# Two visits a chunk to ScalarE's own silu and softplus tables, normalisation in the chunk's second half, two dt*x buffers and eight decay slots

## The chip, the cores and the metric

One Trainium2 chip, the program on all 8 of its cores. The time is that of the slowest core, in microseconds on the device; three runs, the median counts. Each core computes stage 0 for all four batch entries, since its output is normalised over the batch, stage 1 for its own entry, and layer 1 for one half of the tokens of that entry.

## What is computed

Layer 0 is a convolution-attention hybrid with a selective state space scan, in two stages; layer 1 is attention with a mixture of experts behind it and is the same in both kernels. One stage of layer 0, for B=4 batch entries of L=4096 tokens, C=128 channels, E=256 inner channels, N=16 states:

```python
xn = leaky_relu(batchnorm(x))                      # over batch and positions
un = layernorm(u) * ln_gamma + ln_beta             # u: tokens of xn
xm, z = un @ W_in                                  # 256 and 256 columns
xm = silu(causal_conv(xm, 4 taps) + conv_b)
dbl = xm @ W_xp                                    # 8 + 16 + 16 columns: R, B, C
dt = softplus(dbl[..., :R] @ W_dt + b_dt)
h_t = exp(dt * A) * h_(t-1) + dt * B_t * xm        # for each of 256 channels x 16 states
y_t = sum over n of h_t * C_t
out = u + (y + Dp * xm) * silu(z) @ W_out
```

## The kernel before

The tokens are cut into chunks of 512: 32 chunks in stage 0, 8 in stage 1, worked one after the other. Channels lie on the 128 partitions, in two halves h=0 and 1. A chunk t runs through n = 0 to 15 (the states). For each n:
- ScalarE writes `exp(dt * A[n])`, the decay, for both halves into a slot of the ring `work` (line 639, `decays`), LEAD indices ahead.
- VectorE multiplies dt*x, which lies in `dtx_banks`, with the row B[n] into `u_banks` (line 783, a pair: both halves in one instruction of 1024 columns) and scans each half (line 802). For n in SPLIT VectorE makes half 0 only (line 779), GpSimd makes half 1 into the ring `up` (line 894, two indices ahead), and ScalarE puts the decay of half 1 into the PSUM bank `u_banks` (line 645, `decay_in_bank`, the in-bank decay), once the scan before it is done; the scan is line 798.
- GpSimd multiplies both halves with the row C[n] into the ring `hc` of three (line 904).
- TensorE adds that to `y_banks` by an identity matmul, two indices later (line 449, `gather`). An f32 matmul is two passes, so a gather shows as four matmuls.

Between these, each engine's program has the other work of three chunks, at the index n that the tables `PE_AT`, `ACT_AT`, `DVE_AT` and `POOL_AT` give: for chunk t+1 the silu of x, the rows `dbl`, the time step, the gate matmuls and silu of z; for t+2 the layer norm and the convolution; for t-1 the end (`gated`, line 810, `finish`, `residual`, `statistics`). All engines run in order. Semaphores, one for each kind of work, are the only thing between them; the SyncE queue loads the rows B and C, spread over partitions, through DRAM (lines 332 and 344).

ScalarE uses one table set for everything, that of exp and ln. So silu is made of exp(-v), ln(1 + .), exp(-.) on ScalarE (lines 553 to 559) and a product on VectorE (line 765 for x, 756 for z). Softplus is relu(v) plus a series in the ratio exp(-|v|) / (2 + exp(-|v|)): seven ScalarE instructions for each half (lines 588 to 613), two on VectorE (747, 750), and ratio and last sum on GpSimd (232, 237).

`skip` (line 442) begins the sum of chunk t in `y_banks` with Dp * xm, and waits until `gated` of t-1 has read them. `step_x` (line 246) is dt*x for chunk t+1 into `dtx`, and `place_dtx` (line 619) copies it into PSUM at the chunk's end.

Of the kernel before, what the change touches and what calls it, by code (L numbers as in the profile page):

```python
# [14 lines left out]
TABLES = "natural_log_exp_and_others"  # L15
SLOPE = 0.01
EPS = 1e-5
WRING = 6
# [4 lines left out]
LEAD = 2  # L23
SPLIT = (3, 4, 7, 8, 10, 11, 12, 13, 15)
# [6 lines left out]
PE_AT = dict(centre=2, skip=2, dbl=3, var=4, step=(5, 7), finish=5, gate=(10, 13), conv=((13, 14), (15, 16)))  # L31
ACT_AT = dict(x_sigmoid=(0, 1), affine=14, rows=4, centred=3, rstd=4, soft_a=(5, 7), soft_e=(5, 8),
              soft_w=(6, 9), squares=(8, 11), z_sigmoid=(10, 13), normed=12, kept=3)
DVE_AT = dict(silu=(1, 2), gated=1, residual=6, series=(9, 12), gate=(11, 14), statistics=7)
POOL_AT = dict(ratio=(7, 9), scale_rows=5, step=(10, 13), step_x=14)
# [3 lines left out]

ATANH = (1.99999967, 0.66676006, 0.39589371, 0.34226697)  # L40
HALF = ATANH[2] / ATANH[3] / 2
SQ_ADD = ATANH[1] / ATANH[3] - HALF ** 2
TOP_ADD = ATANH[0] / ATANH[3]


def hybrid_kernel(nc, x, bn_gamma, bn_beta, ln_gamma, ln_beta, W_in, conv_w, conv_b, W_xp, W_dt, b_dt, A_log, Dp,
# [30 lines left out]
    with ExitStack() as ctx:  # L77
# [3 lines left out]
        def sem(name):  # L81
# [11 lines left out]
        cols = sb("cols", [P, 12])  # L93
        half_sel = sb("half_sel", [P, 2])
        eps_c, one_c, negone_c, two_c, half_c = (cols[:, i:i + 1] for i in range(5))
        lead_c, zero_c, zeros_c = cols[:, 8:9], cols[:, 9:10], cols[:, 9:12]
# [6 lines left out]
            z_ready0 z_ready1 z_exp0 z_exp1 z_ln0 z_ln1 z_sigmoid0 z_sigmoid1 zs_ready0 zs_ready1 conv_ready0  # L103
            conv_ready1 x_exp0 x_exp1 x_ln0 x_ln1 x_sigmoid0 x_sigmoid1 xm_ready0 xm_ready1 dbl_ready rows_ready
            step_ready0 step_ready1 logits_ready logits_copied step_abs0 step_abs1 step_relu0 step_relu1 step_exp0
            step_exp1 step_ln0 step_ln1 step_inverse0 step_inverse1 step_ratio0 step_ratio1 step_square0
            step_square1 step_square20 step_square21 series_mid0 series_mid1 series_done0 series_done1 dt_ready0
# [33 lines left out]
        dtx = sbs("dtx", [P, HALVES, CH])  # L141
# [6 lines left out]
        sg = sbs("sg", [P, HALVES, CH])  # L148
        xp_rows = sbs("xp_rows", [ROWS, CH])
        pa, pq = (sbs(f"sp_{n}", [P, CH]) for n in "aq")  # L150
        pz, pw = yg[:, 0, :], yg[:, 1, :]
        EG = pa
        ps, pr = (sbs(f"sp_{n}", [P, HALVES, CH]) for n in "sr")
# [9 lines left out]
        evec = sbs("evec", [P, 4, STAGES * HALVES])  # L163
        A_s = sbs("A_s", [P, STAGES * HALVES, N])
        Aexp = pq[:, 0:STAGES * HALVES * N].rearrange("p (g n) -> p g n", n=N)
# [62 lines left out]
        def ratio(engine, t, h):  # L228

            engine.wait_ge(S[f"step_inverse{h}"], OPEN + t + 1)  # L230
            engine.wait_ge(S[f"dt_ready{h}"], OPEN + t)
            engine.tensor_tensor(ps[:, h, :], pz[:, :], pw[:, :], ALU.mult).then_inc(S[f"step_ratio{h}"], 1)

        def time_step(engine, t, h):

            engine.wait_ge(S[f"series_done{h}"], OPEN + t + 1)
            engine.tensor_tensor(dt_s[:, t % 2, h, :], ps[:, h, :], pr[:, h, :], ALU.add).then_inc(S[f"dt_ready{h}"], 1)  # L237

        def step_x(engine, t):

            for h in range(HALVES):
                engine.wait_ge(S[f"dt_ready{h}"], OPEN + t + 1)
                engine.wait_ge(S[f"xm_ready{h}"], OPEN + t + 1)
            engine.wait_ge(S["dtx_placed"], OPEN + t)
            engine.wait_ge(S["up_done"], OPEN + t * len(SPLIT))
            engine.tensor_tensor(dtx[:, :, :], dt_s[:, t % 2, :, :], xm[:, t % 2, :, :], ALU.mult).then_inc(S["dtx_ready"], 1)


        with nc.Block() as block:
# [17 lines left out]
            @block.vector  # L267
            def _(dve):
                dve.memset(mean_w[:, :], 1.0 / C).then_inc(filled, 1)
                dve.memset(eps_c, EPS)  # L270
                dve.memset(one_c, 1.0)
                dve.memset(negone_c, -1.0)
                dve.memset(two_c, 2.0)
                dve.memset(half_c, HALF)
                dve.memset(lead_c, math.log(ATANH[3]))
# [13 lines left out]
        with nc.Block() as block:  # L289
# [78 lines left out]
            def _(pe):  # L368
# [3 lines left out]
                def centre(t, read):  # L372

                    pe.wait_ge(S["leaky_done"], OPEN + t + 1)
                    if t not in SECOND:
                        pe.wait_ge(S[read], OPEN + t)
# [7 lines left out]
                def gate(t, h):  # L384

                    if t in FIRST:
                        pe.wait_ge(S["normed_ready"], OPEN + t + 1)
                    else:
                        pe.wait_ge(S[f"series_done{h}"], OPEN + t + 1)
# [3 lines left out]
                def conv(t, h, taps):  # L393

                    if 0 in taps:
# [3 lines left out]
                        else:  # L399
                            pe.wait_ge(S[f"zs_ready{h}"], OPEN + t)  # L400
# [26 lines left out]
                def finish(t, rows):  # L427

                    pe.wait_ge(S["y_done"], OPEN + (t + 1) * HALVES)
                    pe.wait_ge(S["rows_ready"], OPEN + rows)  # L430
# [22 lines left out]
                def ssm(s, q):  # L453
                    t = T0[s] + q
                    mid, norm = q + 1 < COUNT[s], q + 2 < COUNT[s]
                    normed = t + 2 + norm
                    for k in range(N):
                        if q and mid and k + N == AT["conv"][1][1]:
                            conv(t + 1, 1, HALF_TAPS[1])
                        if norm and k == AT["centre"]:  # L460
                            centre(t + 2, "xm_ready0")
                        if k == AT["skip"]:
                            skip(t)
                        if mid and k == AT["dbl"]:
                            dbl(t + 1)
                        if norm and k == AT["var"]:
                            var(t + 2)
                        if mid and k in AT["step"]:
                            step(t + 1, AT["step"].index(k), t, normed)
                        if q and k == AT["finish"]:  # L470
                            finish(t - 1, t + 1 + mid)
                        if mid and k in AT["gate"]:
                            gate(t + 1, AT["gate"].index(k))
# [8 lines left out]
                for s in range(STAGES):  # L482
                    t0 = T0[s]
                    centre(t0, "zs_ready0")
# [5 lines left out]
                    for h in range(HALVES):  # L490
                        gate(t0, h)
                    dbl(t0)
                    for h in range(HALVES):
                        step(t0, h, t0, t0 + 1)
                    centre(t0 + 1, None)
# [11 lines left out]
            def _(act):  # L507
# [41 lines left out]
                def sigmoid(t, h, source, ready, e, l, g, bias):  # L549

                    act.wait_ge(S[ready], OPEN + t + 1)
                    if bias is None:
                        go(EG[:, :], source[:, :], ACT.Exp, scale=-1.0).then_inc(S[e], 1)  # L553
                    else:
                        go(EG[:, :], source[:, :], ACT.Exp, bias=bias, scale=-1.0).then_inc(S[e], 1)
                    act.wait_ge(S[e], OPEN + t + 1)
                    go(EG[:, :], EG[:, :], ACT.Ln, bias=one_c).then_inc(S[l], 1)  # L557
                    act.wait_ge(S[l], OPEN + t + 1)
                    go(sg[:, h, :], EG[:, :], ACT.Exp, scale=-1.0).then_inc(S[g], 1)

                def z_sigmoid(t, h):

                    act.wait_ge(S[f"xm_ready{h}"], OPEN + t + 1)
                    act.wait_ge(S["z_sigmoid0" if h else "x_sigmoid1" if t in FIRST else "step_inverse1"], OPEN + t + 1)
                    sigmoid(t, h, gate_bank(t, h), f"z_ready{h}", f"z_exp{h}", f"z_ln{h}", f"z_sigmoid{h}", None)

                def x_sigmoid(t, h):

                    act.wait_ge(S[f"zs_ready{h}"], OPEN + t)
                    act.wait_ge(S["x_sigmoid0" if h else "z_sigmoid1"], OPEN + t + h)  # L570
                    if t in SECOND:
                        act.wait_ge(S["step_inverse1"], OPEN + t)
                    sigmoid(t, h, prep[h], f"conv_ready{h}", f"x_exp{h}", f"x_ln{h}", f"x_sigmoid{h}", channel_col(3, t, h))
# [955 lines left out]
```

## Time and profile before

| | us |
|---|---|
| median of three runs (lowest, highest) | 2988.3 (2980.96, 2991.06) |
| the profiled execution: its time, the span of its slowest core | 2988.92, 2986.8 |
| VectorE busy | 2699.8 (90%) |
| TensorE busy | 2437.7 (82%) |
| GpSimd busy | 2269.3 (76%) |
| ScalarE busy | 1932.0 (65%) |
| the part behind 2700: TensorE busy 267.84 of 287.00, granted clock | 0.96 |

The profile shows one execution on the slowest core. Busy is the sum of instruction times with overlaps counted once. The granted clock is the mean of what the chip gave TensorE in a stretch, 1.00 being 2.4 GHz.

### The profile page before, as it was taken

To read this page: it belongs to the slowest core of one execution; us is meant where nothing else is said; L and a number is where in the kernel's file an instruction comes from. 1 tells how busy PE (TensorE), PEld (TensorE's weight loads), DVE (VectorE), ACT (ScalarE), POOL (GpSimd) and SP (SyncE) were. 2 spreads that over 40 slices of the span, in tenths; PEclk is the share of its full clock that TensorE was granted. 3 is DMA by queue.
4 is the path that set the end of the run, shared out by engine and by line. 5 is a ranking of instruction groups with operands and counts; after the bars stand their busy time and mean duration, and the time that the engine had idled before them with its cause. 6 is when DMAs were issued, how large, how long until landed. Compare 5 with 4: busy or idle time off the path is not lost. (4 is left out here: it accounts for less than half of the span.)

```text
span 2986.8 us, 23638 instructions; the slowest of 8 cores (2977.6 to 2986.8 us)
## 1 busy us (share of the span) xinstructions
PE 2437.7 (82%) x5089; PEld 952.4 (32%) x5089; DVE 2699.8 (90%) x2874; ACT 1932.0 (65%) x3342; POOL 2269.3 (76%) x1248
## 2 busy tenths in 40 slices
PE   2899788887888888887888878875798877699999
PEld 0333333333333333332333333321233332254442
DVE  4999999999999999999999999995899999857765
ACT  3766777676766767676776767753766776366651
POOL 0888999899998999899998999984698999810000
PEclk9877999999999989999999999998778999999999
DMA  6766766667666676666666676662776676300000
GB/s 154 167 143 141 165 152 152 150 146 166 152 155 146 150 168 148 152 152 154 156 155 153 143 165 152 152 150 56 183 161 153 144 166 155 92 1 0 1 1 14
DMA packets 84223, 393.39 MB, mean 132 GB/s; under 512 B 18520, under 2 KB 21232, under 8 KB 42480
## 3 DMA queue, kind: packets, MB, share of 16 engines
q1 hardware_dynamic: 84080, 391.89, 57.4%
q14 instruction: 102, 0.84, 0.1%
q8 instruction: 41, 0.67, 0.1%
HBM read 348.87 MB, written 42.99 MB: 131 GB/s over the span
## 5 line engine op out<-in xcount | busy, mean ns | idle before, releaser
L904 POOL TENSOR_TENSOR hc<-work,bc_ring 128x1024 f32<-128x1024 f32 x640 | 1506.7, 2361 | 224.2 <-DVE work L802 106.6
L449 PE MATMUL y_banks<-hc,ident 128*128 128x512 f32 x2560 | 1285.6, 638 | 137.0 <-POOL hc L904 136.9
L802 DVE TENSOR_TENSOR_SCAN work<-work,kept,u_banks 128x512 f32<-128x512 f32 x805 | 1003.8, 1272 | 19.8
L449 PEld LDWEIGHTS y_banks<-hc,ident 128*128 128x128 f32 x2560 | 506.4, 204 | 886.1 <-issue 603.5
L639 ACT ACTIVATE work<-dt_s,A_s 128x512 f32<-128x512 f32 x920 | 624.3, 707 | 1.8 <-DVE dt_s L237 1.2
L645 ACT ACTIVATE u_banks<-dt_s,A_s 128x512 f32<-128x512 f32 x360 | 247.9, 689 | 546.5 <-DVE work L802 467.6
L894 POOL TENSOR_TENSOR up<-dtx,bc_ring 128x512 f32<-128x512 f32 x360 | 459.5, 1276 | 0.0
L798 DVE TENSOR_TENSOR_SCAN work<-u_banks,kept,up 128x512 f32<-128x512 f32 x315 | 396.5, 1259 | 0.0
L783 DVE TENSOR_TENSOR u_banks<-dtx_banks,bc_ring 128x1024 f32<-128x1024 f32 x280 | 344.8, 1231 | 24.3 <-ACT dtx_banks L619 7.3
L402 PE MATMUL prep_banks<-un,w_cv 128*128 128x512 f32 x640 | 318.7, 625 | 20.9 <-ACT un L546 20.9
L390 PE MATMUL prep_banks<-un,w_z 128*128 128x512 f32 x152 | 108.9, 806 | 182.3 <-DVE sp_s L750 182.3
L779 DVE TENSOR_TENSOR u_banks<-dtx_banks,bc_ring 128x512 f32<-128x512 f32 x360 | 246.7, 685 | 0.0
L402 PEld LDWEIGHTS prep_banks<-un,w_cv 128*128 128x128 f32 x640 | 128.5, 201 | 192.5 <-issue 175.0
L1295 ACT ACTIVATE e<-t0s,nk 128x512 f32<-128x512 f32 x128 | 91.9, 721 | 94.2 <-DVE t0s L1355 93.2
L377 PE MATMUL prep_banks<-X,centre_w 128*128 128x512 f32 x76 | 52.4, 779 | 115.0 <-DVE xm L765 71.8
L802 DVE TENSOR_TENSOR_SCAN work<-work,cols,u_banks 128x512 f32<-128x512 f32 x115 | 143.4, 1272 | 2.8
L226 POOL TENSOR_TENSOR ln<-ln 128x512 f32<-128x512 f32 x38 | 48.3, 1271 | 121.8 <-ACT ln L540 121.8
L442 PE MATMUL y_banks<-xm,D_diag 128*128 128x512 f32 x160 | 110.9, 832 | 15.1 <-DVE yg L810 15.0
L553 ACT ACTIVATE sp_a<-prep_banks 128x512 f32<-128x512 f32 x76 | 45.4, 597 | 117.5 <-PE prep_banks L390 117.5
L557 ACT ACTIVATE sp_a<-sp_a,cols 128x512 f32<-128x512 f32 x160 | 115.5, 722 | 5.2
L424 PE MATMUL prep_banks<-xp_rows,w_dt 8*128 8x512 f32 x152 | 87.4, 655 | 31.5 <-DVE X L815 31.5
L390 PEld LDWEIGHTS prep_banks<-un,w_z 128*128 128x128 f32 x152 | 27.2, 223 | 249.7 <-DVE sp_s L750 248.6
(224 smaller groups left out, 2843.8 us busy)
## 6 DMA issues: line engine op xcount, KB each, us to landing
bc_ring<-bc_rows_dram SPq DMA_DIRECT2D x320, 1024.0 KB, 8.4
bc_rows_dram<-xp_rows SPq DMA_DIRECT2D x40, 1024.0 KB, 13.0
X<-in_x_dram SPq DMA_DIRECT2D x5, 2048.0 KB, 17.6
work<-in_L_conv_conv_w_dram SPq DMA_DIRECT2D x2, 512.0 KB
out_dram<-X SPq DMA_DIRECT2D x4, 256.0 KB, 2.2
ew<-in_L_ffn_expert_w_dram SPq DMA_DIRECT2D x1, 512.0 KB
work<-in_L_conv_W_in_dram SPq DMA_DIRECT2D x2, 128.0 KB
w_z<-in_L_conv_W_in_dram SPq DMA_DIRECT2D x2, 128.0 KB
```

Of the source, the lines that this page charges most:

```text
L390: mm(gate_bank(t, h)[:, :], w_z[:, h * P:(h + 1) * P], un[:, t % 2, HIST:HIST + CH], start=True, stop=True).then_inc(S[f"z_ready{h}"], 1)
L402: last = mm(prep[h][:, :], w_cv[:, k, h * P:(h + 1) * P], un[:, t % 2, k:k + CH], start=k == 0, stop=k == TAPS - 1)
L449: last = mm(psum_y[h][:, :], ident[:, :], hc[:, (t * N + n) % HRING, h, :], start=False, stop=n == N - 1)
L557: go(EG[:, :], EG[:, :], ACT.Ln, bias=one_c).then_inc(S[l], 1)
L639: go(work[:, g % WRING, h, :], dt_s[:, t % 2, h, :], ACT.Exp, scale=A_s[:, stage_of(t) * HALVES + h, n:n + 1]).then_inc(S["decay_ready"], 1)
L645: go(psum_u[1][:, :], dt_s[:, t % 2, 1, :], ACT.Exp, scale=A_s[:, stage_of(t) * HALVES + 1, n:n + 1]).then_inc(S["decay_banked"], 1)
L779: dve.tensor_tensor(psum_u[0][:, :], psum_dtx[0][:, :], bc_row(g, 0), ALU.mult).then_inc(S["inputs_done"], 1)
L783: dve.tensor_tensor(u_banks[:, :, :], dtx_banks[:, :, :], row, ALU.mult).then_inc(S["inputs_done"], 1)
L798: dve.tensor_tensor_scan(slot, psum_u[1][:, :], up[:, i % UP_SLOTS, :], first, ALU.mult, ALU.add).then_inc(S["scan_done"], 1)
L802: dve.tensor_tensor_scan(slot, slot, psum_u[h][:, :], first, ALU.mult, ALU.add).then_inc(S["scan_done"], 1)
L894: TT(up[:, i % UP_SLOTS, :], dtx[:, 1, :], bc_row(g, 0), ALU.mult).then_inc(S["up_done"], 1)
L904: TT(hc[:, g % HRING, :, :], work[:, g % WRING, :, :], bc_row(g, 1).rearrange("p (o c) -> p o c", o=1).to_broadcast([P, HALVES, CH]), ALU. ...
```

## The change

Silu and softplus become single ScalarE instructions of the table sets that hold them. In each chunk ScalarE goes to the silu set at n=1 (two silu of x, two of z) and to the softplus set at n=6 (two), and back to the set of exp and ln each time: four table loads a chunk. The products, the series, the ratio and the last sum on VectorE and GpSimd go, and their semaphores and buffers. The z matmuls move from n=10 and 13 to n=2 and 3, behind `skip`; the rows `dbl` then wait for the silu of z, since both use a bank of `prep`. The time-step matmuls stand together at n=5. The layer norm of t+2 (`centre`, `var`, `centred`, `rstd`, `scale_rows`) moves from n=2 to 5 to n=8 to 10, residual and statistics to n=9 and 10. `dtx` has two buffers, and `step_x` moves from n=14 to n=9. The ring `work` has eight slots instead of six, decays are made three indices ahead instead of two, and ten indices instead of nine are split.

```diff
-WRING = 6
+WRING = 8
-LEAD = 2
-SPLIT = (3, 4, 7, 8, 10, 11, 12, 13, 15)
+LEAD = 3
+SPLIT = (4, 5, 6, 9, 10, 11, 12, 13, 14, 15)
...
-DVE_AT = dict(silu=(1, 2), gated=1, residual=6, series=(9, 12), gate=(11, 14), statistics=7)
-POOL_AT = dict(ratio=(7, 9), scale_rows=5, step=(10, 13), step_x=14)
+DVE_AT = dict(gated=1, residual=9, statistics=10)
+POOL_AT = dict(scale_rows=10, step_x=9)
...
-            engine.wait_ge(S["dtx_placed"], OPEN + t)
-            engine.wait_ge(S["up_done"], OPEN + t * len(SPLIT))
-            engine.tensor_tensor(dtx[:, :, :], dt_s[:, t % 2, :, :], xm[:, t % 2, :, :], ALU.mult).then_inc(S["dtx_ready"], 1)
+            if t >= 2:
+                engine.wait_ge(S["dtx_placed"], OPEN + t - 1)
+                engine.wait_ge(S["up_done"], OPEN + (t - 1) * len(SPLIT))
+            engine.tensor_tensor(dtx[:, t % 2, :, :], dt_s[:, t % 2, :, :], xm[:, t % 2, :, :],
+                                 ALU.mult).then_inc(S["dtx_ready"], 1)
...
+                    if t not in FIRST:
+                        pe.wait_ge(S["zs_ready1"], OPEN + t + 1)
                     for h in range(HALVES):
                         last = mm(rows_bank(t)[0:ROWS, :], w_xp[:, h, :], xm[:, t % 2, h, :],
...
+                def z_silu(t, h):
+
+                    act.wait_ge(S[f"z_ready{h}"], OPEN + t + 1)
+                    if t >= 2:
+                        act.wait_ge(S["y_done"], OPEN + (t - 1) * HALVES)
+                    go(zs[:, t % 2, h, :], gate_bank(t, h)[:, :], ACT.Silu).then_inc(S[f"zs_ready{h}"], 1)
+
+                def silu(t):
+
+                    act.preload_act_table_set(SILU_TABLES)
+                    for h in range(HALVES):
+                        x_silu(t, h)
+                    for h in range(HALVES):
+                        z_silu(t, h)
+
+                def softplus(t):
+
+                    act.preload_act_table_set(SOFTPLUS_TABLES)
+                    for h in range(HALVES):
+                        act.wait_ge(S[f"step_ready{h}"], OPEN + t + 1)
+                        go(dt_s[:, t % 2, h, :], step_bank(t, h)[:, :], ACT.Softplus,
+                           bias=channel_col(1, t, h)).then_inc(S[f"dt_ready{h}"], 1)
...
+                        if mid and n == AT["silu"]:
+                            silu(t + 1)
+                            act.preload_act_table_set(TABLES)
...
+                        if mid and n == AT["softplus"]:
+                            softplus(t + 1)
+                            act.preload_act_table_set(TABLES)
```

The order of ScalarE's program at the start of a chunk, from `place_dtx` to the copy of the rows, before (`sg` takes the sigmoid of x, `xp_rows` the rows):

```order
L619 COPY dtx_banks<-dtx 128x1024
L639 ACTIVATE work<-dt_s,A_s 128x512 x2
L555 ACTIVATE sp_a<-prep_banks,evec 128x512
L557 ACTIVATE sp_a<-sp_a,cols 128x512
L559 ACTIVATE sg<-sp_a 128x512
L639 ACTIVATE work<-dt_s,A_s 128x512
L625 COPY kept<-work 128x4
```

and the same place in the changed kernel:

```order
L567 COPY dtx_banks<-dtx 128x1024
L587 ACTIVATE work<-dt_s,A_s 128x512 x3
L573 COPY kept<-work 128x4
L540 ACT_TABLE_LOAD
L529 ACTIVATE xm<-prep_banks,evec 128x512 x2
L536 ACTIVATE zs<-prep_banks 128x512 x2
L614 ACT_TABLE_LOAD
L587 ACTIVATE work<-dt_s,A_s 128x512 x2
L573 COPY kept<-work 128x4
L593 ACTIVATE u_banks<-dt_s,A_s 128x512
L587 ACTIVATE work<-dt_s,A_s 128x512 x2
L561 COPY xp_rows<-prep_banks 40x512
```

Decays (into `work`) stood between the two silu of x before; now the whole visit, with the silu of z, stands between two groups of them. The order of TensorE's program around `skip` (`y_banks<-xm,D_diag`), before:

```order
L402 MATMUL prep_banks<-un,w_cv 128x512 x2
L449 MATMUL y_banks<-hc,ident 128x512 x4
L377 MATMUL prep_banks<-X,centre_w 128x512
L442 MATMUL y_banks<-xm,D_diag 128x512 x2
L449 MATMUL y_banks<-hc,ident 128x512 x2
L412 MATMUL prep_banks<-xm,w_xp 40x512 x2
```

and now (`w_z` is the weight of z, `w_xp` that of the rows; here a matmul counts once, in the trace it shows as two):

```order
L377 MATMUL prep_banks<-un,w_cv 128x512 x2
L423 MATMUL y_banks<-hc,ident 128x512 x4
L416 MATMUL y_banks<-xm,D_diag 128x512 x2
L364 MATMUL prep_banks<-un,w_z 128x512
L423 MATMUL y_banks<-hc,ident 128x512 x2
L364 MATMUL prep_banks<-un,w_z 128x512
L423 MATMUL y_banks<-hc,ident 128x512 x2
L389 MATMUL prep_banks<-xm,w_xp 40x512 x2
```

The centring matmul has left this place, and the two z matmuls have come in behind `skip`, with a gather between them. GpSimd's program from the chunk's middle on, now (`up` of n=9 to 15, the product `hc` of n=7 to 13):

```order
L788 TENSOR_TENSOR up<-dtx,bc_ring 128x512
L798 TENSOR_TENSOR hc<-work,bc_ring 128x1024
L788 TENSOR_TENSOR up<-dtx,bc_ring 128x512
L223 TENSOR_TENSOR dtx<-dt_s,xm 128x1024
L798 TENSOR_TENSOR hc<-work,bc_ring 128x1024
L213 TENSOR_TENSOR ln<-ln 128x512
L788 TENSOR_TENSOR up<-dtx,bc_ring 128x512
L798 TENSOR_TENSOR hc<-work,bc_ring 128x1024
```

`step_x` (into `dtx`) and the row scaling (`ln`) stand together at n=9 and 10, where before `step_x` stood at n=14 and the scaling at n=5.

## Rows read from the trace of the kernel before

**Rows 1.** The page's first line.

```profile
span 2986.8 us, 23638 instructions; the slowest of 8 cores (2977.6 to 2986.8 us)
```

**Rows 2.** Windows of one chunk: length, busy of each engine, clock, DMA share, GB/s.

```profile
204.10:265.80 61.70, 56.08 (x99) 21.04 (x98) 59.29 (x59) 41.69 (x73) 55.20 (x31) 0.78 0.64 148
1006.20:1067.90 61.70, 51.64 (x105) 20.20 (x105) 60.62 (x61) 43.12 (x76) 56.73 (x32) 0.92 0.68 153
2171.70:2233.40 61.70, 56.55 (x102) 21.25 (x101) 59.19 (x59) 42.29 (x75) 55.69 (x31) 0.80 0.69 155
```

**Rows 3.** Timeline of VectorE, the `gated` of four chunks: start, duration.

```profile
149.05 1.29 DVE L810 TENSOR_TENSOR yg<-zs,y_banks 128x512 f32<-128x512 f32 x2 [0.16 <-PE y_banks L449]
212.29 1.28 DVE L810 TENSOR_TENSOR yg<-zs,y_banks 128x512 f32<-128x512 f32 x2 [1.49 <-PE y_banks L449]
277.19 1.28 DVE L810 TENSOR_TENSOR yg<-zs,y_banks 128x512 f32<-128x512 f32 x2 [3.15 <-PE y_banks L449]
338.89 1.28 DVE L810 TENSOR_TENSOR yg<-zs,y_banks 128x512 f32<-128x512 f32 x2
```

**Rows 4.** Groups of VectorE: silu, gate and series instructions.

```profile
L765 DVE SCALAR_TENSOR_TENSOR xm<-prep_banks,evec,sg 128x512 f32<-128x512 f32 x80 | 58.1, 727 | 24.4 <-ACT sg L559 24.4
L750 DVE SCALAR_TENSOR_TENSOR sp_s<-prep_banks,sp_s 128x512 f32<-128x512 f32 x76 | 52.6, 692 | 2.6
L747 DVE SCALAR_TENSOR_TENSOR prep_banks<-prep_banks,sp_q 128x512 f32<-128x512 f32 x76 | 51.2, 674 | 0.0
L756 DVE TENSOR_TENSOR zs<-sg,prep_banks 128x512 f32<-128x512 f32 x76 | 50.3, 662 | 0.0
```

**Rows 5.** Timeline of VectorE in a steady chunk.

```profile
1009.16 1.23 DVE L783 TENSOR_TENSOR u_banks<-dtx_banks,bc_ring 128x1024 f32<-128x1024 f32 x1
...
1012.92 1.23 DVE L783 TENSOR_TENSOR u_banks<-dtx_banks,bc_ring 128x1024 f32<-128x1024 f32 x1
...
1017.19 1.28 DVE L810 TENSOR_TENSOR yg<-zs,y_banks 128x512 f32<-128x512 f32 x2
1018.39 1.23 DVE L783 TENSOR_TENSOR u_banks<-dtx_banks,bc_ring 128x1024 f32<-128x1024 f32 x1
...
1022.66 0.69 DVE L779 TENSOR_TENSOR u_banks<-dtx_banks,bc_ring 128x512 f32<-128x512 f32 x1
...
1025.75 0.67 DVE L779 TENSOR_TENSOR u_banks<-dtx_banks,bc_ring 128x512 f32<-128x512 f32 x1
...
1028.95 1.23 DVE L783 TENSOR_TENSOR u_banks<-dtx_banks,bc_ring 128x1024 f32<-128x1024 f32 x1
```

**Rows 6.** Groups of GpSimd: the product with C and the split input.

```profile
L904 POOL TENSOR_TENSOR hc<-work,bc_ring 128x1024 f32<-128x1024 f32 x640 | 1506.7, 2361 | 224.2 <-DVE work L802 106.6 <-DVE work L798 85.8 <-PE y_banks L449 27.3
L894 POOL TENSOR_TENSOR up<-dtx,bc_ring 128x512 f32<-128x512 f32 x360 | 459.5, 1276 | 0.0
```

**Rows 7.** Timeline of TensorE at low clock (first row) and later.

```profile
203.67 2.28 PE L449 MATMUL y_banks<-hc,ident 128*128 128x512 f32 x4
...
1061.14 1.88 PE L402 MATMUL prep_banks<-un,w_cv 128*128 128x512 f32 x4
1062.86 1.88 PE L449 MATMUL y_banks<-hc,ident 128*128 128x512 f32 x4
```

**Rows 8.** Groups of ScalarE: decays, the first step of z's silu, the table load.

```profile
L639 ACT ACTIVATE work<-dt_s,A_s 128x512 f32<-128x512 f32 x920 | 624.3, 707 | 1.8 <-DVE dt_s L237 1.2
L553 ACT ACTIVATE sp_a<-prep_banks 128x512 f32<-128x512 f32 x76 | 45.4, 597 | 117.5 <-PE prep_banks L390 117.5
L283 ACT ACT_TABLE_LOAD x1 | 1.3, 1283 | 0.7 <-PEq L1509 0.7
```

**Rows 9.** Timeline at the first stage's start: the row loads, the first input.

```profile
68.61 30.63 SPq L344 DMA_DIRECT2D bc_ring<-bc_rows_dram  x6
...
80.71 1.23 DVE L783 TENSOR_TENSOR u_banks<-dtx_banks,bc_ring 128x1024 f32<-128x1024 f32 x1 [1.56 <-ACT dtx_banks L619]
```

**Rows 10.** The page's DMA issues: KB each, us to landing.

```profile
bc_ring<-bc_rows_dram SPq DMA_DIRECT2D x320, 1024.0 KB, 8.4
```

More of the change, by code:

```diff
@@ L15 @@
 TABLES = "natural_log_exp_and_others"
+SILU_TABLES, SOFTPLUS_TABLES = "silu_and_others", "softplus"
 SLOPE = 0.01
 EPS = 1e-5
-WRING = 6
+WRING = 8
 GROUP = 2
@@ L683, in ssm @@
                             normed(t + 2)
-                        if mid and n in AT["z_sigmoid"]:
-                            z_sigmoid(t + 1, AT["z_sigmoid"].index(n))
                         if q + 3 < COUNT[s] and n == AT["affine"]:
@@ L712, in _ @@
                     normed(t0)
-                    for h in range(HALVES):
-                        x_sigmoid(t0, h)
-                    z_sigmoid(t0, 0)
-                    rows(t0)
-                    z_sigmoid(t0, 1)
-                    soft_a(t0, 0)
-                    soft_e(t0, 0)
-                    soft_w(t0, 0)
+                    silu(t0)
                     centred(t0 + 1)
                     square(t0 + 1)
-                    squares(t0, 0)
-                    soft_a(t0, 1)
-                    soft_e(t0, 1)
-                    soft_w(t0, 1)
+                    rows(t0)
+                    softplus(t0)
+                    act.preload_act_table_set(TABLES)
                     rstd(t0 + 1)
-                    squares(t0, 1)
+                    decays(t0, 0)
+                    place_dtx(t0)
+                    for n in range(1, LEAD):
+                        decays(t0, n)
                     carry(t0 + 1, 1)
                     normed(t0 + 1)
-                    for n in range(LEAD):
-                        decays(t0, n)
-                    place_dtx(t0)
                     for q in range(COUNT[s]):
@@ L827, in ssm @@
                         scans(t, q, n)
-                        if mid and n in AT["silu"]:
-                            silu(t + 1, AT["silu"].index(n))
                         if q and n == AT["gated"]:
                             gated(t - 1)
-                        if mid and n in AT["gate"]:
-                            gate(t + 1, AT["gate"].index(n))
-                        if mid and n in AT["series"]:
-                            series(t + 1, AT["series"].index(n))
                         if q and n == AT["residual"]:
@@ L864, in _ @@
                     scale_rows(dve, t0)
-                    for h in range(HALVES):
-                        silu(t0, h)
-                    for h in range(HALVES):
-                        gate(t0, h)
-                    for h in range(HALVES):
-                        ratio(dve, t0, h)
-                        series(t0, h)
-                        time_step(dve, t0, h)
                     step_x(dve, t0)
```

179 lines of the change are left out of this document (41 added, 138 removed).

## Prediction

> **What bounds the kernel now.** I read the busy shares first, then windows of one chunk each. The span is 2986.8 us [rows 1]. In a chunk of the steady part VectorE is busy 60.62 of 61.7 us, and where a row starts while the one before still drains the overlap counts once, so that is nearly all of it; GpSimd is busy 56.7, TensorE 51.6, ScalarE only 43.1 [rows 2]. The 40 chunks of the two stages make 40 x 61.7 = 2468 us; what lies behind them (attention, feed-forward) is not touched. `gated` follows `gated` by 61.7 us (277.19 to 338.89). Where TensorE's granted clock is 0.78 to 0.80 [rows 2], the interval is 64.9 (212.29 to 277.19), and VectorE sat idle for TensorE's last sum ahead of three of them, 0.16, 1.49 and 3.15 us [rows 3]. So a chunk is VectorE's own work in order, and what comes late for it is a sum of TensorE at low clock.
>
> **What VectorE loses.** The two silu products, two gate products and four series steps of a chunk take 727, 662, 674 and 692 ns [rows 4]: 2 x 2.755 = 5.5 us by durations, some 5.1 by spacing, as neighbours overlap. An index n with a pair input takes 3.76 us from start to start (1009.16 to 1012.92), 3.63 where something independent follows (1012.92 to 1017.19 is 4.27, less 0.64 for a silu product between); a split index takes 3.09, and 3.20 ahead of a pair (1025.75 to 1028.95) [rows 5]. The new chunk by these spacings, split indices 4, 5, 6 and 9 to 15: n=0 to 3 with the two `gated` (1.20 [rows 5]) 3.76 + 3.63 + 1.20 + 3.76 + 3.63 = 16.0; n=4 to 6 2 x 3.09 + 3.2 = 9.4; n=7 and 8 7.4; n=9 to 15 6 x 3.09 + 3.3 = 21.8; residual and statistics, of the gate product's size, 2 x 0.6 = 1.2. Sum **55.8 us** against 61.7.
>
> **Does GpSimd keep up?** It loses two ratios and two time steps and gains one `up`: 16 x 2.31 + 10 x 1.23 + 1.23 + 2.31 = 52.8 us (durations 2361 and 1276 ns [rows 6] less an overlap of 0.05). It is no bound over a chunk, but over n=9 to 15 it needs 3.54 an index against 3.09. Take 0 as the end of a chunk's last scan. With `step_x` (2.31) now ahead of n=9's product and the row scaling (1.23) ahead of n=10's, GpSimd starts the product of n=8 at -23.0, ends that of n=12 at -2.9, the `up` of n=15 at -1.7 and the last product at 5.2. VectorE needs that `up` at -1.4 (its last index starts at -3.3; input and first scan are 1.9): 0.3 us to spare. I take no stall here; it costs what it is late by.
>
> **The silu visit, on which the sum hangs.** ScalarE now does, in program order, three decays' exponentials, a load, two silu of x, two of z, the load back, and only then the decays of n=5 and 6 and the in-bank decay of n=4. The z matmuls have moved behind `skip`, which waits for `gated`. TensorE adds the product of n=13 once GpSimd has it, at 0.6, then does half a convolution, then n=14 and 15, each four matmuls at a spacing of 1.72 (1061.14 to 1062.86 [rows 7]): with the end of the last 7.7. VectorE wants to start `gated` at 7.5, so it waits 0.2 to 0.3 and ends it at 9.1. `skip` is 1.8 to 10.9, z for half 0 two matmuls, 0.9, one gather 1.7, z for half 1 0.9 and its tail: 14.5. Silu of it 0.6 (597 ns from a PSUM bank without a bias), the load back 1.28 [rows 8]: 16.4. Two exponentials of 0.62 (707 ns [rows 8] less overlap), a state copy, the in-bank decay: ready at 18.4. VectorE needs it at 16.4 + 1.9 = 18.3. Stall 0.1 to 0.2. So the first load, hidden in the wait for z, costs nothing, and the second nearly nothing, but the cover is used up: each further 1 us between `gated` and the end of that load is 1 us a chunk. The cover is LEAD 3 and the eight slots: with LEAD 2 VectorE would have to stop one index, three microseconds, sooner.
>
> **The softplus visit** stands at n=6, behind an in-bank decay that may start at 22.7: that decay and one exponential 1.2, load 1.3, two softplus 1.3, load 1.3, two exponentials 1.2, centring and squares 1.2: 30.2. The in-bank decay of n=9, next on ScalarE, can't begin before 33.3. Hidden, with 3 us of cover. No row shows a silu or softplus of ScalarE; nearest are the exponential's 597 to 707 ns [rows 8], and I take 0.6 to 0.7; with 0.8 the visits grow by 0.1 to 0.4 and the sum by 4 us a tenth on the last silu.
>
> The price of a switch in mid-stream is unknown too: the one load in this trace, 1283 ns, stands at the very start with no work ahead of it [rows 8]. Below: 1.28 with the next instruction right behind. Above: the engine runs dry first and fills again, which I bound by twice the row, 2.6. I take 1.28, the row itself. The Trainium skill ("ScalarE: Activation LUTs", section "What ACT_TABLE_LOAD costs") says that each switch to another set also has a DRAIN of about 1380 ns, some 2.66 us in all; an estimate by that page makes the stall of the silu visit 1.5 us a chunk instead of 0.15 and the time some 52 us more. The trace's only load can't tell.
>
> **Sum.** Steady chunk 55.8 + 0.3 + 0.2 = 56.3: gain 5.4. 38 chunks prepare another one; about six of them (three from 142 us on, three at the second stage's start) lie where the clock is low [rows 2]. There four matmuls take 2.28 instead of 1.88 [rows 7], 2.1 of spacing: four convolution halves and the gathers from n=11 on fall behind GpSimd, the last sum comes at 11.2 instead of 7.7, `gated` waits 3.7, and the silu visit ends another 1.2 too late: 61 us. Before, such a chunk took (338.89 - 149.05) / 3 = 63.3 [rows 3]; gain 2.3. The last chunk of each stage gains only 0.8, by its tenth split index. At a stage's start the series chain goes, but the row store and load stay: rows are ready some 0.4 us earlier, so the load is issued at 68.2 instead of 68.61 [rows 9] and lands 8.4 later [rows 10], at 76.6, where the first input now stands at 80.71 [rows 9]: 4 us, and I add 0.5 for the shorter work behind it.
> 32 x 5.4 + 6 x 2.3 + 2 x 0.8 + 2 x 4.5 = 172.8 + 13.8 + 1.6 + 9.0 = 197.2. Span 2789.6. The profiled execution took 2988.9 us, 2.1 above its span and 0.6 above the median of the three runs: 2789.6 + 2.1 - 0.6 = 2791, given as **2790 us**.
>
> **Rivals.**
> A (forecast), 0.47: as above, own range 2765 (no stall but at low clock) to 2830 (another 1.1 us a chunk).
> B, 0.30: a switch costs about twice the load, or the visit ends 1 to 2 us late for another reason. 38 x 1.3 = 49 on top, **2840**, up to 2895. For it: no cover is left there. Against: no row shows more than the load.
> C, 0.08: TensorE's low clock spreads, as its busy share in a chunk rises from 51.6 / 61.7 = 84% to 51.6 / 56.3 = 92%. With every chunk at 61 the gain is 32 x 0.7 + 13.8 + 10.6 = 47: **2940**; with half of them, 2865. Against: in the attention part of the table above TensorE is busier and its clock is 0.96.
> D, slower, 0.06: the sets are fetched anew at each switch and come as late as a DMA lands, 8.4 us [rows 10]. The silu visit's end is 7.1 late; the softplus visit's two loads 14.2 less 3 of cover: 18 us a chunk, 38 x 18 - 197 = +487, **3480**. It decides from a load of 4.1 us on, where both visits lose (4.1 - 1.3) + (5.6 - 3) = 5.4, the gain. Against: 1283 ns at the start, while the DMAs of X were being issued. Another 0.04 for a loss by other ways, as an `up` of n=15 that is late in each chunk.
> E, 0.03: within 0.3% (9 us, about what a measurement of this kernel can tell from no change), by a stall of just 5.4. The last 0.02: below 2762.
> Range: A, B and the milder half of C, 2762 to 2915. Faster 0.87, same 0.03, slower 0.10.
>
> **What would show it.** `gated` to `gated` 56 to 57 us; no silu, gate and series rows on VectorE; 240 pair and 400 single inputs instead of 280 and 360; 159 table loads, and behind each whether ScalarE's next instruction starts at once (A), a microsecond later (B) or much later (D). VectorE's waits in a steady chunk should be two: `gated` for TensorE (0.3), and the h=1 scan of n=4 for the in-bank decay (0.2). The softplus visit is hidden if VectorE never waits for the decay of n=9; a wait of VectorE for `up` shows the 0.3 us of margin gone. The granted clock by chunk tells C. I am wrong if the chain `gated`, `skip`, z, silu, load is longer than I walked it; likeliest by a `skip` at half clock behind TensorE's wait for `gated`, 0.8 to 1.7 us a chunk.

## The result, and the profile after

The changed kernel takes 2833 us. Two of its four timed runs gave 2832.02 and 2833.38 us; in the other two the cores of one die ran at a lower granted clock (0.88 to 0.90 against 0.92) and the times were 2896 and 2917 us, which are left out here. The ratio to the kernel before is 0.9485 (95% interval 0.9468 to 0.9502): 154 us faster. Forecast were 2790 us, that is 197 us faster, in a range of 2762 to 2915. VectorE's saving and the price of the table loads held; a fifth of the gain stayed away, and one wait took more than that.

The page's first line, and a window of one chunk (columns as in [rows 2]):

```profile
span 2831.5 us, 22034 instructions; the slowest of 8 cores (2822.0 to 2831.5 us)
```

```profile
1005.48:1063.51 58.03, 50.47 (x106) 20.03 (x105) 55.21 (x53) 35.90 (x60) 53.10 (x29) 0.91 0.70 163
```

VectorE has 55.21 us of work in 58.03 now, against 60.62 in 61.7 in [rows 2]: the work fell by 5.4 us a chunk, the chunk only by 3.7. Most of what stands between is in VectorE's waits. First those of 25 steady chunks (400 to 1900 us; us in total, times, longest), then `gated` of two chunks in a row, which answer to [rows 3]:

```profile
DVE yg L718 <- PE y_banks L423: 43.9, 25, 1.9
DVE work L706 <- ACT u_banks L593: 5.6, 25, 0.2
```

```profile
1014.69 1.28 DVE L718 TENSOR_TENSOR yg<-zs,y_banks 128x512 f32<-128x512 f32 x2 [1.74 <-PE y_banks L423]
...
1072.69 1.29 DVE L718 TENSOR_TENSOR yg<-zs,y_banks 128x512 f32<-128x512 f32 x2 [1.79 <-PE y_banks L423]
```

They are exactly the two waits that the prediction named. The second has the size given (0.2). The first is 1.75 us on average instead of 0.3, and it stands in every chunk. The silu visit on ScalarE's timeline:

```profile
1007.13 1.28 ACT L540 ACT_TABLE_LOAD   x1
1008.43 0.69 ACT L529 ACTIVATE xm<-prep_banks,evec 128x512 f32<-128x512 f32 x1
1011.26 0.69 ACT L529 ACTIVATE xm<-prep_banks,evec 128x512 f32<-128x512 f32 x1 [2.14 <-PE prep_banks L377]
1018.91 0.60 ACT L536 ACTIVATE zs<-prep_banks 128x512 f32<-128x512 f32 x1 [6.96 <-PE prep_banks L364]
1021.49 0.60 ACT L536 ACTIVATE zs<-prep_banks 128x512 f32<-128x512 f32 x1 [1.98 <-PE prep_banks L364]
1022.10 1.28 ACT L614 ACT_TABLE_LOAD   x1
1023.40 1.33 ACT L587 ACTIVATE work<-dt_s,A_s 128x512 f32<-128x512 f32 x2
```

The load back starts as the last silu ends and ScalarE's next instruction as the load ends, 1.30 us in all. So a switch in mid-stream costs the load alone, and the drain of some 1380 ns more that the Trainium skill ("ScalarE: Activation LUTs", "What ACT_TABLE_LOAD costs") gives does not show here; by an estimate from that page the second wait would have been 1.5, and it was 0.2. Silu takes 597 to 687 ns, softplus 684: the exponential's price. The softplus visit (1031.19 to 1035.05) delays nothing: the in-bank decay of n=9 waits 2.14 us for its scan.

Where the sum came late, TensorE's timeline tells. The rows from the gather of n=9 on, the next gathers and convolution halves, and the next chunk's `skip` (`y_banks<-xm,D_diag`):

```profile
1048.89 2.71 PE L423 MATMUL y_banks<-hc,ident 128*128 128x512 f32 x4 [3.86 <-POOL hc L798]
1053.64 3.56 PE L423 MATMUL y_banks<-hc,ident 128*128 128x512 f32 x4 [2.05 <-POOL hc L798]
1057.04 1.88 PE L377 MATMUL prep_banks<-un,w_cv 128*128 128x512 f32 x4
1058.76 1.88 PE L423 MATMUL y_banks<-hc,ident 128*128 128x512 f32 x4
1060.47 1.88 PE L377 MATMUL prep_banks<-un,w_cv 128*128 128x512 f32 x4
...
1074.03 1.98 PE L416 MATMUL y_banks<-xm,D_diag 128*128 128x512 f32 x4 [1.38 <-DVE yg L718]
```

TensorE idles 3.86 us ahead of the gather of n=9 and 2.05 ahead of that of n=10, as GpSimd makes `step_x` and the row scaling there; and four matmuls that take 1.88 us otherwise take 3.56. The granted clock is 0.53 from 1053.64 to 1057.04 us, about the level of 1.2 GHz, and 1.00 from there to 1072 us. Behind it four convolution halves and the gathers of n=11 to 15 follow without a gap until `gated`. I had walked that chain with 1.72 for each, and with no lost time ahead of it. How much of the 1.75 us is the clock's, the second experiment tells: 1.2. `skip` itself, which I had feared for, runs at full clock (1.98 us) behind its 1.38 of idle time.

### The profile page after: what moved, and what is told of

It reads as the page before. It is cut to its first block and busy times, and to the rows that moved or that the text cites. A ratio compares the mean times of both kernels' runs of the same rounds, so it can differ in the third digit from the quotient of the medians.

```text
span 2831.5 us, 22034 instructions; the slowest of 8 cores (2822.0 to 2831.5 us)
## 1 busy us (share of the span) xinstructions
PE 2397.1 (85%) x5089; PEld 954.5 (34%) x5089; DVE 2475.0 (87%) x2542; ACT 1636.7 (58%) x2699; POOL 2131.8 (75%) x1136
## 5 line engine op out<-in xcount | busy, mean ns | idle before, releaser
L798 POOL TENSOR_TENSOR hc<-work,bc_ring 128x1024 f32<-128x1024 f32 x640 | 1500.6, 2355 | 220.1 <-DVE work L710 155.3
L423 PE MATMUL y_banks<-hc,ident 128*128 128x512 f32 x2560 | 1363.6, 668 | 266.7 <-POOL hc L798 266.0
L788 POOL TENSOR_TENSOR up<-dtx,bc_ring 128x512 f32<-128x512 f32 x400 | 508.9, 1272 | 0.9 <-DMA bc_ring<-bc_rows_dram 0.9
L706 DVE TENSOR_TENSOR_SCAN work<-u_banks,kept,up 128x512 f32<-128x512 f32 x350 | 441.9, 1263 | 10.0 <-ACT u_banks L593 7.6
L691 DVE TENSOR_TENSOR u_banks<-dtx_banks,bc_ring 128x1024 f32<-128x1024 f32 x240 | 295.5, 1231 | 36.2 <-DMA bc_ring<-bc_rows_dram 22.6
L536 ACT ACTIVATE zs<-prep_banks 128x512 f32<-128x512 f32 x76 | 45.4, 597 | 329.7 <-PE prep_banks L364 329.7
L416 PE MATMUL y_banks<-xm,D_diag 128*128 128x512 f32 x160 | 79.1, 617 | 53.9 <-DVE yg L718 53.9
L529 ACT ACTIVATE xm<-prep_banks,evec 128x512 f32<-128x512 f32 x80 | 55.0, 687 | 109.5 <-PE prep_banks L377 109.1
L718 DVE TENSOR_TENSOR yg<-zs,y_banks 128x512 f32<-128x512 f32 x80 | 51.3, 683 | 75.0 <-PE y_banks L423 75.0
L1118 PE MATMUL y_banks<-QTs,KTs 128*128 128x512 f32 x176 | 91.9, 608 | 10.1 <-DVE t0s L1245 9.2
L1245 DVE TENSOR_TENSOR t0s<-y_banks,nq 128x512 f32<-128x512 f32 x88 | 60.3, 689 | 35.5 <-PE y_banks L1118 34.9
L223 POOL TENSOR_TENSOR dtx<-dt_s,xm 128x1024 f32<-128x1024 f32 x38 | 89.5, 2355 | 0.0
```

What stands on the lines that cost most here:

```text
L423: last = mm(psum_y[h][:, :], ident[:, :], hc[:, (t * N + n) % HRING, h, :], start=False, stop=n == N - 1)
L691: dve.tensor_tensor(u_banks[:, :, :], dtx_banks[:, :, :], row, ALU.mult).then_inc(S["inputs_done"], 1)
L706: dve.tensor_tensor_scan(slot, psum_u[1][:, :], up[:, i % UP_SLOTS, :], first, ALU.mult, ALU.add).then_inc(S["scan_done"], 1)
L788: TT(up[:, i % UP_SLOTS, :], dtx[:, t % 2, 1, :], bc_row(g, 0), ALU.mult).then_inc(S["up_done"], 1)
L798: TT(hc[:, g % HRING, :, :], work[:, g % WRING, :, :], bc_row(g, 1).rearrange("p (o c) -> p o c", o=1).to_broadcast([P, HALVES, CH]), ALU. ...
L1118: mm(bank[k % 3][:, :], KTs[:, k * P:(k + 1) * P], part(QTs, c), start=True, stop=True).then_inc(S["scores_ready"], 1)
```

## The experiments

**Theory H**: the 1.75 us ahead of `gated` come from TensorE's clock after idle time, with no slack behind. **Rival P**: GpSimd's last products are late and TensorE only follows. **Rival Q**: it is the amount of work that TensorE has between n=12 and `gated`. **Rival B**: the table sets hold ScalarE up. Intervals are `gated` to `gated` in the steady part. Except where a core is named they are of the slowest core. A span is of one profiled execution.

### The convolution one index earlier

```diff
-PE_AT = dict(..., conv=((13, 14), (15, 16)))
+PE_AT = dict(..., conv=((12, 13), (14, 15)))
-ACT_AT = dict(..., normed=12, ...)
+ACT_AT = dict(..., normed=11, ...)
```

> Changed kernel with the four convolution halves one index earlier on TensorE (12 to 15 instead of 13 to 16) and the normalised tile on ScalarE at n=11 instead of 12. Theory H (the 1.74 us that VectorE waits ahead of `gated` in each chunk come from TensorE: it idles 3.9 and 2.1 us ahead of the gathers of n=9 and 10, does the latter at half clock, 3.4 us instead of 1.7, and then has no idle time left until `gated`): a convolution half now fills the idle time, the last sum comes 1.7 us or more earlier, `gated` to `gated` falls from 58.03 to 56.2 us, the span by 38 x 1.8 = 68 us to about 2763. Rival P (GpSimd's products of n=13 to 15 are late, TensorE only follows them): no change, 58.0. Rival B (the switches of the table sets hold ScalarE up): the wait turns up as a longer one for the in-bank decay of n=4, interval still 57.5 or more.

Measured: ratio to the kernel before 0.9286 (0.9158 to 0.9414), span 2765.8, interval 56.30. No wait ahead of `gated` is left; in 24 chunks this is all:

```profile
DVE work L706 <- ACT u_banks L593: 5.3, 24, 0.2
```

P and B are out as the cause of the 1.75 us: neither GpSimd's work nor the loads were touched. The half clock is still there, but it has moved:

```profile
1017.40 3.78 PE L423 MATMUL y_banks<-hc,ident 128*128 128x512 f32 x4 [3.87 <-POOL hc L798]
1020.98 3.06 PE L377 MATMUL prep_banks<-un,w_cv 128*128 128x512 f32 x4
1023.88 1.88 PE L423 MATMUL y_banks<-hc,ident 128*128 128x512 f32 x4
```

The slow gather is now that of n=9 (first row), and part of the convolution half behind it is slow too. The gather of n=10 (third row) runs at full clock, and three convolution halves follow it instead of four. Both its clock and the amount of work behind it have changed, so this run alone can't tell H from Q.

### More work for TensorE in its idle time

```diff
+FILL = {11: 4, 12: 2}
...
+                        if q and k in FILL:
+                            pe.wait_ge(S["resid_done"], OPEN + t)
+                            for _ in range(FILL[k]):
+                                mm(bank_b[:, :], centre_w[:, :], tile(t), start=True, stop=True)
```

> Changed kernel with six more matmuls of 128x512 a chunk on TensorE (centring weights times a tile, into the bank that the residual has just left, the result is not used): four ahead of the gather of n=9, two ahead of that of n=10, 5.2 us of work in the places where TensorE idles 3.9 and 2.1 us; nothing else changes. Theory H: the gather of n=10 runs at full clock (1.9 instead of 3.6 us in the timeline), `gated` comes 1.5 us earlier although TensorE has more to do, interval 56.4 to 56.8, span about 2780. Rival Q (it is only TensorE's amount of work between n=12 and `gated`, not its clock): no gain, 58.0 or a little more, as the matmuls delay the gathers by up to 0.5 us. Rival P: 58.0.

Measured: span 2787.6, 44 us less than the changed kernel (2831.5) with 228 matmuls more (456 in the trace's count of two passes each). Interval 56.83. TensorE's timeline in the same place, line 452 being the added work:

```profile
1024.10 3.60 PE L452 MATMUL prep_banks<-X,centre_w 128*128 128x512 f32 x8
1028.13 1.98 PE L424 MATMUL y_banks<-hc,ident 128*128 128x512 f32 x4 [0.44 <-POOL hc L803]
1029.95 1.88 PE L452 MATMUL prep_banks<-X,centre_w 128*128 128x512 f32 x4
1032.89 1.98 PE L424 MATMUL y_banks<-hc,ident 128*128 128x512 f32 x4 [1.06 <-POOL hc L803]
1034.71 1.88 PE L378 MATMUL prep_banks<-un,w_cv 128*128 128x512 f32 x4
```

The gather of n=10 takes 1.98 instead of 3.56, and the wait ahead of `gated` 0.52 instead of 1.74. H is shown for 1.2 of the 1.74 us: the same program with more to do on the engine that was late is faster, because the engine isn't idle. The 0.5 left are not the clock's, nor a delay by the added matmuls, since both gathers behind them still wait for GpSimd (0.44 and 1.06). From n=11 on each gather starts as GpSimd ends its product, 3.54 us apart. For n=12, the product and its gather:

```profile
1037.56 2.37 POOL L803 TENSOR_TENSOR hc<-work,bc_ring 128x1024 f32<-128x1024 f32 x1
1039.98 1.98 PE L424 MATMUL y_banks<-hc,ident 128*128 128x512 f32 x4
```

The product of n=13 ends 0.9 us behind the chunk's last scan, where the prediction had 0.6. That is the prediction's own path at full clock, and a small share of rival P: 0.5 us instead of the 0.2 to 0.3 forecast.

### What a table load costs, where it shows and where not

At the visit's end, behind the silu of z, one more load (softplus's set, then back):

```diff
                             silu(t + 1)
+                            act.preload_act_table_set(SOFTPLUS_TABLES)
                             act.preload_act_table_set(TABLES)
```

> Changed kernel with one more table load a chunk behind the silu of z (softplus's set, then that of exp and ln), at the end of the silu visit. If a switch costs its 1.28 us and the cover of the visit is used up, as predicted (VectorE waits 0.17 us for the in-bank decay of n=4): that wait grows to 1.4 to 1.5, the interval from 58.03 to 59.3, the span by 37 x 1.28 = 47 us to about 2879. If a switch costs 2.66 in this place: 98 us more. If there is other cover: less than 20 us more.

Measured: the granted clock of cores 4 to 7 was lower in this execution (median 0.904, against 0.917 on cores 0 to 3), so I read core 1. Its span is 2867.7 us, 40 more than the same core of the changed kernel (2827.3), and the chunk shown has an interval of 59.15. VectorE's wait for the in-bank decay of n=4 there:

```profile
1044.77 1.28 DVE L707 TENSOR_TENSOR_SCAN work<-u_banks,cols,up 128x512 f32<-128x512 f32 x1 [1.47 <-ACT u_banks L593]
```

0.17 + 1.28 = 1.45: the whole load shows, and no drain. The rest of the 47 us expected went into the other wait, which is 1.58 us on average here (39.4 us in 25 chunks) instead of 1.75; I have not followed why. And at the visit's head:

```diff
+                    act.preload_act_table_set(SOFTPLUS_TABLES)
                     act.preload_act_table_set(SILU_TABLES)
```

> Changed kernel with one more table load a chunk at the head of the silu visit (softplus's set, then silu's), ahead of the silu of x. The load is 1.28 us in a place where ScalarE later waits 7.0 us for the first z matmul: no cost, span within 8 us of 2831. If ScalarE itself bounded the visit: 1.28 x 38 = 49 us more.

Measured: span 2831.4 against 2831.5, no cost. The two loads stand at 1007.01 and 1008.30, the silu of z still waits 6.96 us for its matmul. So of the two loads of the silu visit only the one behind the silu of z can be seen in the time. Those of the softplus visit were not doubled; behind them ScalarE still waits 2.14 us for a scan.

### Decays two ahead instead of three

```diff
-LEAD = 3
+LEAD = 2
```

> Changed kernel with LEAD 2 instead of 3 (eight slots as before): decays are made two indices ahead. Prediction's step: the silu visit then starves VectorE one index sooner. ScalarE has the decays of n=0 to 3 ahead of the visit instead of n=0 to 4, and makes that of n=4 first behind it, so the scan of half 0 of n=4 waits as well as the in-bank decay; by the timeline the visit's end is at 1023.4 and half 0 of n=4 would be there at 1024.0, where VectorE wants it at 1024.0, so the wait is small: 0.5 to 1.2 us a chunk, 20 to 45 us more. If the sentence of the prediction (one index, three microseconds, sooner) is right in full: 3 us a chunk, 114 us more.

Measured: span 2830.6, no cost; the 20 to 45 us expected were too much as well. VectorE's wait moves from the in-bank decay to the decay of half 0 of n=4:

```profile
DVE yg L718 <- PE y_banks L423: 40.3, 23, 1.8
DVE work L710 <- ACT work L587: 6.8, 23, 0.3
```

So the prediction's sentence that LEAD 2 would stop VectorE 3 us sooner is refuted. At n=1 ScalarE makes the decays of n + LEAD = 3 ahead of the visit with LEAD 2, and that of n=4 comes first after the visit, 0.6 us behind its end, just when it is wanted. I had counted an index twice. Eight slots with LEAD 2 were run, six were not.

### `step_x` back at n=14

```diff
-POOL_AT = dict(scale_rows=10, step_x=9)
+POOL_AT = dict(scale_rows=10, step_x=14)
```

> Changed kernel with `step_x` of the next chunk back at n=14 on GpSimd (9 in the change; the two buffers stay but are no longer needed by this order). GpSimd then makes dt*x from -1.7 to 0.6 around the chunk's end, ScalarE copies it until 1.7, and VectorE's first input waits 1.6 us for it. Theory H adds: the products of n=9 to 13 come 2.3 us earlier, TensorE does not idle long enough ahead of the gather of n=10 to drop its clock, and `gated` no longer waits. Sum 55.8 + 1.6 + 0.2 = 57.6 against 58.03: span 10 to 20 us less than the change. Without H's part (the clock has nothing to do with step_x): 55.8 + 1.6 + 0.2 + 0.2 to 1.7, up to 59.3, span 50 us more.

Measured: span 2869.9, 38 us more than the change; intervals of 58.1 in some chunks and of 59.6 to 59.8 in others, 59.0 on average. VectorE's waits in 23 chunks:

```profile
DVE u_banks L691 <- ACT dtx_banks L567: 49.4, 23, 2.2
DVE work L706 <- ACT u_banks L593: 22.1, 21, 1.9
```

The first input waits 2.2 us for `place_dtx` where 1.6 were worked out, the wait ahead of `gated` is gone, and up to 1.9 us come back at the in-bank decay of n=4. TensorE shows why. The gather of n=10 runs at half clock in 17 of 23 chunks, behind the same 2.77 us of idle time each. That costs nothing: `gated` comes 2.2 us later here, and by the last gather TensorE has caught up and waits 0.2 to 0.3 us for GpSimd. What costs is the `skip` (L416), which now stands behind 3.2 us of idle time. Two chunks, each with VectorE's scan behind the in-bank decay:

```profile
950.03 1.98 PE L423 MATMUL y_banks<-hc,ident 128*128 128x512 f32 x4 [2.77 <-POOL hc L798]
972.76 3.46 PE L416 MATMUL y_banks<-xm,D_diag 128*128 128x512 f32 x4 [3.19 <-DVE yg L718]
983.69 1.28 DVE L706 TENSOR_TENSOR_SCAN work<-u_banks,kept,up 128x512 f32<-128x512 f32 x1 [1.70 <-ACT u_banks L593]
...
1009.59 3.53 PE L423 MATMUL y_banks<-hc,ident 128*128 128x512 f32 x4 [2.77 <-POOL hc L798]
1032.33 1.98 PE L416 MATMUL y_banks<-xm,D_diag 128*128 128x512 f32 x4 [3.17 <-DVE yg L718]
1041.74 1.28 DVE L706 TENSOR_TENSOR_SCAN work<-u_banks,cols,up 128x512 f32<-128x512 f32 x1 [0.17 <-ACT u_banks L593]
```

`skip` and the matmuls of z behind it are slow in 13 of the 23 chunks, and those are the long ones. This is the error that the prediction feared for the change (a `skip` at half clock, 0.8 to 1.7 us); it came in this order of work, not in that one. So two `dtx` buffers with the early `step_x` are worth 1.0 us a chunk on balance. The expectation's first number (57.6) was wrong, since I had the clock drop gone for good.

### Nine split indices

```diff
-SPLIT = (4, 5, 6, 9, 10, 11, 12, 13, 14, 15)
+SPLIT = (4, 5, 9, 10, 11, 12, 13, 14, 15)
```

> Changed kernel with nine split indices instead of ten (n=6 a pair again), all else as changed. The tenth split is worth 3.76 - 3.09 = 0.67 us of VectorE a chunk by the spacings, less 0 to 0.1 of a boundary: interval 58.6, span 23 to 27 us more than the change. If VectorE is no longer the bound (GpSimd or TensorE is, through the wait ahead of `gated`): no cost, or a gain, since GpSimd has 1.23 us less to do.

Measured: span 2851.3, 20 us more. But not by 0.6 in each chunk: most intervals are 58.17, some 60.2 to 60.8. VectorE's busy time is 55.8 us a window instead of 55.2, the 0.6 expected. The rest is H again. In a chunk of 58.17 one gather runs at half clock, that of n=9, and `gated` waits 0.52, as with the added matmuls; in one of 60.25 both do, and it waits 2.6:

```profile
762.98 3.78 PE L423 MATMUL y_banks<-hc,ident 128*128 128x512 f32 x4 [3.26 <-POOL hc L798]
767.72 3.78 PE L423 MATMUL y_banks<-hc,ident 128*128 128x512 f32 x4 [0.97 <-POOL hc L798]
```

The second of them has only 0.97 us of idle time ahead of it, but the gather before it was at half clock already. VectorE also waits 0.79 for the in-bank decay of n=4, where the change has 0.17. ScalarE's rows show the reason: n=6 is a pair again, so three decays stand between the load and the in-bank decay instead of two, 0.62 us more.

```profile
1032.91 1.95 ACT L587 ACTIVATE work<-dt_s,A_s 128x512 f32<-128x512 f32 x3
```

In a chunk of 58.17 the sum is 58.03 + 0.67 + 0.62 - 1.22 = 58.1: the tenth split saves time on two engines, and the change gives that back to TensorE's clock in each chunk.

### The version that is faster than both

The early convolution, and both z matmuls ahead of the gather of n=0:

```diff
-PE_AT = dict(skip=2, gate=(2, 3), ...
+PE_AT = dict(skip=2, gate=(2, 2), ...
-                        if mid and k in AT["gate"]:
-                            gate(t + 1, AT["gate"].index(k))
+                        for h in range(HALVES):
+                            if mid and k == AT["gate"][h]:
+                                gate(t + 1, h)
```

> As e1_conv_early (convolution halves at 12 to 15, normalised tile at n=11), and both z matmuls at index 2 on TensorE, ahead of the gather of n=0 instead of around it. In e1 VectorE's one wait left is 0.22 us a chunk for the in-bank decay of n=4, behind the silu visit. If the chain `gated`, `skip`, z, silu, load sets it: z of half 1 comes 1.7 us earlier, the wait goes, the interval is 55.9 instead of 56.1 or so, 8 us less than e1. If something else holds ScalarE there: no difference.

Measured: ratio to the kernel before 0.9194 (0.9046 to 0.9342), three of its five runs took 2755.47 to 2757.18 us, span 2753.6, 12 us less than with the early convolution alone. Interval 55.95, and from 400 to 1750 us VectorE waits for nothing. This is 0.15 above the prediction's 55.8: the sum of VectorE's spacings was right, and VectorE is the bound again.

### Eleven split indices

To that, n=8 is split too, once with `step_x` at n=9 and once at n=7.

```diff
-SPLIT = (4, 5, 6, 9, 10, 11, 12, 13, 14, 15)
+SPLIT = (4, 5, 6, 8, 9, 10, 11, 12, 13, 14, 15)
```

> As e6_conv_gate, with n=8 split too: eleven split indices, eight in a row from 8 to 15. VectorE's own work falls by 0.67 us a chunk to 55.2, GpSimd's rises by 1.23 to 54.0, and in the row of eight GpSimd loses 0.45 an index; the `up` of n=15, in time by nothing in the changed kernel, comes 0.5 to 1.2 us late. If VectorE alone bounds: interval 55.3, span 25 us less than e6. If GpSimd's lag bounds, as the margin of the prediction says: VectorE waits for `up` at n=13 to 15, 1 us or more, interval 56.0 to 56.6, no gain or a loss of up to 25 us.

> As e10, with `step_x` at n=7 instead of 9 on GpSimd, where GpSimd still waits 0.3 to 0.8 us an index for scans. If the lag is what costs: part of the 2.31 us is taken from idle time, the `up` of n=15 is 0.5 to 1 us earlier than in e10, interval 55.4 to 56.0. If the total of GpSimd's work is what costs: as e10.

Measured: intervals 55.89 and 55.90, spans 2748.0 and 2748.5, 2749.8 and 2750.2 us in one run each; some 0.2% below the ten indices, too little to be told from them by one run. VectorE's 0.67 us are taken back by a new wait, for GpSimd, twice a chunk; first with `step_x` at 9, then at 7:

```profile
DVE work L707 <- POOL up L789: 13.9, 48, 0.4
```

```profile
DVE work L707 <- POOL up L789: 14.0, 48, 0.4
```

Moving `step_x` did nothing: behind the product of n=4 GpSimd pauses for 0.26 us and then no more until the chunk's end in either, so only the total counts. In the changed kernel GpSimd's last `up` ends at 1061.91 and VectorE's scan starts at 1062.01, 0.05 later than it could: the margin of 0.3 that I gave was none.

## Why the prediction was right, and where it missed

**VectorE's work.** Right. 60.62 to 55.21 us of busy time a chunk, 240 pair and 400 single inputs, and 55.95 where nothing waits against 55.8.

**GpSimd keeps up.** Right for the ten splits, with no margin instead of 0.3; an eleventh shows it.

**The silu visit and the switch.** Right in its working and price, counted from `gated`: 1.283 us a load, 0.17 of stall, 0.1 to 0.2 foretold; cover used up (one more load at the tail makes the wait 1.3 longer), the head free. The rival with a switch of twice the load is out, and so is the slow one with 8.4.

**`gated` waits 0.2 to 0.3.** This is the step that failed: "TensorE adds the product of n=13 once GpSimd has it, at 0.6, ... at a spacing of 1.72". The spacing is right, the start is not: TensorE came out of the gather of n=10 late, since that ran at half clock, and was behind GpSimd until `gated`. The gather of n=13 starts at 1065.62, 2.3 us behind the last scan instead of 0.6. The wait measured 1.74, of which 1.2 are the clock's and 0.5 GpSimd's product of n=13, which came at 0.9. I had named the clock after idle time as the likeliest error, at `skip`; it struck earlier in the order, at the gather of n=10, behind the idle time that the moved `step_x` and row scaling make. Its size lies in the 0.8 to 1.7 given, but that was worked out for another place. The trace of the kernel before had the sign: two matmuls that take 1.02 us otherwise take 2.05 behind an idle time.

```profile
1017.42 2.05 PE L377 MATMUL prep_banks<-X,centre_w 128*128 128x512 f32 x2 [2.37 <-DVE xm L765]
```

The prediction looked for idle time only where TensorE waits for `gated`, not where the change makes new idle time. The steady chunk: 55.95 without waits, 1.74 and 0.17 for the two, and 0.1 to 0.2 of overlap that a waiting instruction loses, 58.03; forecast 56.3. 32 steady chunks at 1.73 more are 55 us; the span misses 197.2 - 155.3 = 42, as the chunks and the starts below gave more than forecast.

**The chunks at low clock.** Wrong in the direction that helps, and partly luck: forecast 61 us each, measured 59.54, 58.78 and 58.41 for those behind 141.26 us. The matmuls' 2.28 us of [rows 7] appear nowhere in the run after (four take 1.88, with those after idle time at half clock), so there the change gained 189.84 - 176.73 = 13.1 us in three chunks where 6.9 were foretold. Rival C did not come. The low stretch is not tied to a place in the program: in that one execution of the kernel before, the window 204.10 to 265.80 has a granted clock of 0.78 to 0.85 on six cores but 0.94 and 0.97 on cores 4 and 5, and the window 2171.70 to 2233.40 has 0.80 on cores 4 to 7 but 0.94 to 0.97 on the others. Whether the change keeps it away, no run here settles, as each of the two kernels has one profile.

**A stage's start.** Forecast 4 us for the first input, measured 2.3 (80.71 to 78.40). The wait for the rows' load is as walked (first row below, SyncE's queue; then VectorE), but the whole start is 1.3 us later, since the weights came later: folding them starts at 44.63 instead of 42.79.

```profile
69.95 32.71 SPq L318 DMA_DIRECT2D bc_ring<-bc_rows_dram  x7
...
78.40 1.23 DVE L691 TENSOR_TENSOR u_banks<-dtx_banks,bc_ring 128x1024 f32<-128x1024 f32 x1 [11.03 <-DMA bc_ring<-bc_rows_dram]
```

From the first input to the first `gated` the changed kernel is another 5.5 us shorter, and from the last `gated` of the first stage to the first of the second 11.8 us (112.4 instead of 124.2).

## What to carry to other kernels

Before counting on a chain of an engine at full speed, look where the change makes it idle: the cost of the idle time is not the idle time but the slow work behind it, and it counts where nothing slack follows until the next wait. Work that has no date (here the next chunk's convolution) is best put into that gap; even idle matmuls paid here. And a table set's switch is priced by what waits behind it: the same 1.28 us cost all or nothing, depending on which side of ScalarE's own wait it stood.

## What the runs showed of the hardware

A table load took 1.283 us on average over 159 of them, with the instructions around it back to back in the visits shown, while GpSimd, VectorE and the DMA queues were busy. Silu and softplus, 597 to 687 ns for 128x512, cost what an exponential does (597 to 707 ns). TensorE's four matmuls took up to 3.78 us instead of 1.88 behind idle times of 2.0 to 3.9 us in these programs, and kept full clock behind 1.38. The length of the idle time alone did not decide: with `step_x` at n=14 the same 2.77 us left a gather at 1.98 us in 6 chunks and made it 3.48 to 3.62 in 17, and in the nine-split kernel 0.97 us behind a slow gather did not bring the clock back. Which gather is hit changed with the program, and in these two kernels from chunk to chunk.
